# Norm stages of the feed-forwards: block two normalised on ScalarE and transposed among the first products, tails by a third transpose

### Which function is being tuned?

```python
h = tok(x)
h = h + attn0(layernorm(h));  h = h + ffn0(layernorm(h))   # 8 routed experts + 1 shared, silu-gated, F = 384
h = h + attn1(layernorm(h));  h = h + ffn1(layernorm(h))   # 3 routed + 1 shared, silu-gated, F = 384
h = h + attn2(layernorm(h));  h = h + ffn2(layernorm(h))   # attn2 ends in its own gelu feed-forward (one "expert", g2) and a norm
h = h + attn3(layernorm(h));  h = h + ffn3(layernorm(h))   # experts with gelu; own 256 tokens of each core only
```

### Which lines change?

In every norm stage with `split` the doubled copy `twice` is gone: three transposes for each tile (columns 0 to 127, columns 64 to 191, and columns 128 to 191 once more over partitions 0 to 63) stand in place of two. In f0, f1, g2 and f2 (`apart=True`) the second block goes another way. Its rows are normalised by ScalarE (Identity with a scale and an offset, the offset being -mean * rstd from VectorE and GpSimd) where they were normalised by VectorE; its transposes stand in TensorE's order behind the first product of the experts, and the split of the router's weights stands behind the first block's low parts. The optional `tails` is used by no stage. Blank lines are left out here.

```diff
         pool.tensor_tensor(rstd[:, tiles], variance[:, tiles], k.minus_half[:, tiles], ALU.pow).then_inc(rstd_ready, 1)
-def norm_stage(phase, k, name, src, router=None, normalise=True, split=False, tiles=TILES, ready=()):
+def norm_stage(phase, k, name, src, router=None, normalise=True, split=False, tiles=TILES, ready=(), tails=None, banks_read=None, apart=False):
...
     stats, moments = sb("stats", [P, tiles, 6]), sb("moments", [P, tiles, 2])
     variance, rstd = sb("variance", [P, tiles]), sb("rstd", [P, tiles])
     psT = banks(k, 4, 2, KC)
+    apart = apart and blocks == 2
+    if apart and normalise:
+        minus_mean, offset = sb("minus_mean", [P, tpb]), sb("offset", [P, tpb])
+        second_ready = sem("second_ready")
     own_sem, moments_ready, rstd_ready, xn_ready, transposed, xnT_ready, low_ready = (
         sem("own"), sem("moments_ready"), sem("rstd_ready"), sem("xn_ready"), sem("transposed"), sem("xnT_ready"), sem("low_ready"))
     xn = k.xn if normalise else src
-    if split:
-        twice, twice_ready = sb("twice", [P, tiles, 2, TAIL]), sem("twice_ready")
+    copies = 3 if tails else 2
+    if tails:
+        tail_twice, tail_low = tails
     if R:
         KR, CR = (KP, 1) if R.hidden else (P, 2)
...
     def gpsimd(pool):
         if normalise:
             inverse_roots(pool, k, rstd, variance, blocks, tpb, moments_ready, rstd_ready)
+        if normalise and apart:
+            pool.wait_ge(rstd_ready, 2)
+            pool.tensor_tensor(offset[:, :], minus_mean[:, :], rstd[:, tpb:2 * tpb], ALU.mult).then_inc(rstd_ready, 1)
     steps_done = {"moments": 0, "rows": 0}
...
             last = dve.bn_aggr(moments[:, t, :], stats[:, t, :])
         own.step(last)
         tiles_of = slice(g * tpb, (g + 1) * tpb)
+        if apart and g == 1:
+            dve.tensor_scalar(minus_mean[:, :], moments[:, tiles_of, 0], -1.0, None, ALU.mult)
         dve.tensor_scalar(variance[:, tiles_of], moments[:, tiles_of, 1], LN_EPS, None, ALU.add).then_inc(moments_ready, 1)
         steps_done["moments"] = g + 1
...
         if normalise:
             for g in range(steps_done["moments"], blocks):
                 moments_of(dve, g)
-            for g in range(steps_done["rows"], blocks):
+            for g in range(steps_done["rows"], 1 if apart else blocks):
                 rows_of(dve, g)
             own = stage.norm_own
-        if R and R.shared:
-            own.step(dve.memset(k.comb[:, E, :], 1.0))
-        if R:
+
+        def router_parts():
+            if R.shared:
+                own.step(dve.memset(k.comb[:, E, :], 1.0))
             dve.wait_ge(router_in, 16 * loads)
             weights = w1 if R.hidden else wr
             if EP > E:
                 own.step(dve.memset(wr[:, :, E:EP], 0.0))
             own.step(dve.tensor_scalar(w_high, weights[:, :, :], *SAME))
             dve.tensor_tensor(w_low, weights[:, :, :], w_high.bitcast(F32), ALU.subtract).then_inc(w_split, 1)
+
+        if R and not apart:
+            router_parts()
         if split:
             for g in range(blocks):
                 cols = slice(g * block, (g + 1) * block)
-                dve.wait_ge(xnT_ready, 2 * g + 1)
+                dve.wait_ge(xnT_ready, copies * g + 1)
                 dve.tensor_tensor(k.x_low[:, cols], psT[:, g % 2, 0, 0:block], k.x_high[:, cols].bitcast(F32), ALU.subtract)
-                dve.wait_ge(xnT_ready, 2 * g + 2)
+                dve.wait_ge(xnT_ready, copies * g + copies)
+                if tails:
+                    dve.tensor_tensor(tail_low[0:TAIL, cols], psT[0:TAIL, g % 2, 1, 0:block], k.x_tail[0:TAIL, cols].bitcast(F32),
+                                      ALU.subtract)
                 dve.tensor_tensor(k.x_tail[TAIL:P, cols], psT[TAIL:P, g % 2, 1, 0:block], k.x_tail[TAIL:P, cols].bitcast(F32),
                                   ALU.subtract).then_inc(low_ready, 1)
+                if R and apart and g == 0:
+                    router_parts()
     def route_vector(dve):
...
             own.step(instruction)
             yield
+    def turn(pe, g):
+        if not normalise:
+            for signal, value in ready[g:g + 1]:
+                pe.wait_ge(signal, value)
+        if g == 0 and banks_read:
+            pe.wait_ge(*banks_read)
+        if g >= 2:
+            pe.wait_ge(low_ready if split else xnT_ready, g - 1)
+        for t in range(tpb):
+            tile, cols = g * tpb + t, slice(t * P, (t + 1) * P)
+            if normalise and apart and g == 1:
+                pe.wait_ge(second_ready, t + 1)
+            elif normalise:
+                pe.wait_ge(xn_ready, tile + 1)
+            if split:
+
+                pe.transpose(psT[:, g % 2, 0, cols], xn[:, tile, 0:P], k.ident[:, :])
+                pe.transpose(psT[:, g % 2, 1, cols], xn[:, tile, TAIL:D], k.ident[:, :])
+                last = pe.transpose(psT[0:TAIL, g % 2, 1, cols], xn[:, tile, P:D], k.ident[:, :])
+            else:
+                for j in range(KC):
+                    last = pe.transpose(psT[0:KP, g % 2, j, cols], xn[:, tile, j * KP:(j + 1) * KP], k.ident[:, :])
+        last.then_inc(transposed, 1)
+
     def tensor(pe):
-        for g in range(blocks):
-            if not normalise:
-                for signal, value in ready[g:g + 1]:
-                    pe.wait_ge(signal, value)
-            if g >= 2:
-                pe.wait_ge(low_ready if split else xnT_ready, g - 1)
-            if split:
-                pe.wait_ge(twice_ready, g + 1)
-            for t in range(tpb):
-                tile, cols = g * tpb + t, slice(t * P, (t + 1) * P)
-                if normalise:
-                    pe.wait_ge(xn_ready, tile + 1)
-                if split:
-                    pe.transpose(psT[:, g % 2, 0, cols], xn[:, tile, 0:P], k.ident[:, :])
-                    last = pe.transpose(psT[:, g % 2, 1, cols], twice[:, tile].rearrange("p a b -> p (a b)"), k.ident[:, :])
-                else:
-                    for j in range(KC):
-                        last = pe.transpose(psT[0:KP, g % 2, j, cols], xn[:, tile, j * KP:(j + 1) * KP], k.ident[:, :])
-            last.then_inc(transposed, 1)
+        for g in range(1 if apart else blocks):
+            turn(pe, g)
     def route_tensor(pe):
...
         last.then_inc(logits_ready, 1)
     def scalar(act):
-        if split:
-
-            for g in range(blocks):
-                if normalise:
-                    act.wait_ge(xn_ready, (g + 1) * tpb)
-                else:
-                    for signal, value in ready[g:g + 1]:
-                        act.wait_ge(signal, value)
-                tail = xn[:, g * tpb:(g + 1) * tpb, P:D].unsqueeze(2)
-                act.activation(twice[:, g * tpb:(g + 1) * tpb], tail.to_broadcast([P, tpb, 2, TAIL]), ACT.Copy).then_inc(twice_ready, 1)
         for g in range(blocks):
+            if apart and normalise and g == 1:
+                act.wait_ge(rstd_ready, 3)
+                for t in range(tpb):
+                    act.activation(xn[:, tpb + t, :], src[:, tpb + t, :], ACT.Identity, scale=rstd[:, tpb + t:tpb + t + 1],
+                                   bias=offset[:, t:t + 1]).then_inc(second_ready, 1)
             act.wait_ge(transposed, g + 1)
             cols = slice(g * block, (g + 1) * block)
             if split:
                 act.activation(k.x_high[:, cols], psT[:, g % 2, 0, 0:block], ACT.Copy).then_inc(xnT_ready, 1)
                 act.activation(k.x_tail[:, cols], psT[:, g % 2, 1, 0:block], ACT.Copy).then_inc(xnT_ready, 1)
+                if tails:
+                    act.activation(tail_twice[:, cols], psT[:, g % 2, 1, 0:block], ACT.Copy).then_inc(xnT_ready, 1)
             else:
                 act.activation(k.xnT[:, :, cols], psT[0:KP, g % 2, :, 0:block], ACT.Copy).then_inc(xnT_ready, 1)
...
     stage = Stage(sync=sync, vector=vector, tensor=tensor, scalar=scalar, gpsimd=gpsimd)
     stage.turned = low_ready if split else xnT_ready
+    stage.second_block = (lambda pe: turn(pe, 1)) if apart else None
     stage.done = ((stage.turned, blocks),)
     stage.router = Stage(tensor=route_tensor, scalar=route_scalar, vector=route_vector) if R else None
...
                     last = split_product(pe, psA[:, slot + part, 0:block], wa_high[:, e2], wa_low[:, e2], k,
                                          slice(part * F + f * P, part * F + (f + 1) * P), slice(b * block, (b + 1) * block))
                 last.then_inc(features, 1)
+                if e == 0 and b == 0 and f == 0 and norm.second_block:
+                    norm.second_block(pe)
             if e == 0 and b == 0 and weighted:
                 norm.router.tensor(pe)
...
                 pool.idle_vector, pool.first_block = attention.anchor_columns, lambda dve: norm.moments_of(dve, 0)
                 run(nc, [attention.setup, pool, attention.split, norm, attention, f0_weights.first_loads()])
             with Phase(nc, "") as phase:
```

(8 more changed lines are left out.)

### What does the profiler show before the change?

The page is one execution under the profiler, slowest core; times in us unless marked ns, Lnnn a source line. Parts: engine busy times, 40 slices in busy tenths (PEclk is TensorE's granted clock), DMA queues, the critical chain, the costliest instruction groups (busy, mean ns, idle before and its releaser), DMA issues. The chain is left out here.

```text
span 1070.7 us, 12990 instructions; the slowest of 8 cores (1061.4 to 1070.7 us)
## 1 busy us (share of the span) xinstructions
PE 866.6 (81%) x4240; PEld 686.2 (64%) x4240; DVE 719.7 (67%) x1713; ACT 485.0 (45%) x715; POOL 373.4 (35%) x504
## 2 busy tenths in 40 slices
PE   3688888778999997897899698948992777763896
PEld 3656666467888886556788558837882523332885
DVE  4677664457667676235756573687998589886796
ACT  2238777442333332203332331534552278893773
POOL 2128777573454430404340050043521122244220
PEclk9758999969999999798999799968996756565899
DMA  5211112020112000501000500030102000001340
GB/s 120 52 37 31 30 30 82 1 82 30 52 43 70 12 1 1 169 0 41 1 1 1 122 0 1 1 81 28 42 1 102 2 1 1 1 1 27 138 156 30
DMA packets 23795, 43.38 MB, mean 41 GB/s; under 512 B 10704, under 2 KB 15184, under 8 KB 23728
## 3 DMA queue, kind: packets, MB, share of 16 engines
q1 hardware_dynamic: 23728, 42.55, 14.0%
HBM read 37.60 MB, written 0.20 MB: 35 GB/s over the span
## 5 line engine op out<-in xcount | busy, mean ns | idle before, releaser
L838 PE MATMUL psum<-f_wb_split,f_hid_high 128*128 128x384 f32 x440 | 132.8, 367 | 10.7 <-DVE xn L938 8.4
L866 ACT ACTIVATE f_hid_high<-f_hid 128x512 fp32r<-128x512 f32 (+1 forms) x158 | 89.6, 567 | 73.9 <-DVE f_hid L892 70.1
L892 DVE TENSOR_TENSOR f_hid<-f_silu,psum 128x512 f32<-128x512 f32 x78 | 53.6, 688 | 92.4 <-ACT f_silu L858 92.3
L905 DVE TENSOR_TENSOR f_hid_low<-f_hid,f_hid_high 128x512 fp32r<-128x512 f32 (+1 forms) x158 | 103.5, 663 | 17.8 <-ACT f_hid_high L866 15.0
L840 PE MATMUL psum<-f_wb_split,f_hid_low 128*128 128x192 f32 x440 | 111.6, 254 | 0.0
L1367 POOL TENSOR_TENSOR a_expo_low<-po_expo,a_expo_high 128x1024 fp32r<-128x1024 f32 x42 | 100.0, 2411 | 16.7 <-PE psum L1149 8.5
L858 ACT ACTIVATE f_silu<-psum 128x512 f32<-128x512 f32 x78 | 46.7, 599 | 108.4 <-PE psum L320 108.4
L838 PEld LDWEIGHTS psum<-f_wb_split,f_hid_high 128*128 128x128 f32 x440 | 84.4, 192 | 16.4 <-issue 13.7
L840 PEld LDWEIGHTS psum<-f_wb_split,f_hid_low 128*128 128x128 f32 x440 | 85.7, 195 | 1.4
L320 PE MATMUL psum<-x_high,f_wa_high 128*128 128x512 f32 x188 | 77.6, 413 | 10.2 <-DVE f_hid L892 7.7
L938 DVE SCALAR_TENSOR_TENSOR h<-psum,f_weight,h 128x192 f32<-128x192 f32 x208 | 75.0, 412 | 4.1 <-PE psum L840 1.5
(11 more groups left out here) (373 smaller groups left out, 2223.2 us busy)
## 6 DMA issues: line engine op xcount, KB each, us to landing
f_w_wa<-in_f_in SPq DMA_DIRECT2D x21, 768.0 KB, 5.2
f_w_wb<-in_f_out SPq DMA_DIRECT2D x8, 576.0 KB, 6.1
f_w_wb<-in_f_out SPq DMA_DIRECT2D x13, 288.0 KB, 3.4
f_w_wa<-in_f_in SPq DMA_DIRECT2D x8, 256.0 KB, 2.6
po_expo<-in_x SPq DMA_DIRECT2D x2, 768.0 KB, 8.3
a_q<-po_qk_high SPq DMA_DIRECT2D x12, 128.0 KB, 2.4
a_k<-po_qk_high SPq DMA_DIRECT2D x12, 128.0 KB, 2.4
f_w_wb<-in_f_out SPq DMA_DIRECT2D x8, 192.0 KB, 2.3
```

Source lines behind the costliest of these rows:

```text
L838: pe.matmul(psD[:, s % OUT_SLOTS * tpb + t, 0:2 * D], hid_high[:, s % 2, f, cols], wb_split[:, e2, f].rearrange("p a b -> p (a b)"), start ...
L866: act.activation(hid_high[:, s % 2, f, :], hid[:, n % HID_SLOTS, :], ACT.Copy).then_inc(high_ready, 1)
L892: dve.tensor_tensor(hid[:, n % HID_SLOTS, :], silu[:, n % 2, :], psA[:, 2 * (n % 2) + 1, 0:block], ALU.mult).then_inc(chunk_ready, 1)
L905: dve.tensor_tensor(hid_low[:, s % 2, f, :], hid[:, slot, :], hid_high[:, s % 2, f, :].bitcast(F32), ALU.subtract).then_inc(hidden, 1)
```

### How long did it take before?

| | us |
|---|---|
| time, median of 3 runs | 1080.85 (1075.22 to 1089.66) |
| the profiled execution: its time | 1072.54 |
| its span on the slowest core (core 0) | 1070.7, other cores 1061.4 to 1069.1 |
| TensorE matmuls busy | 866.6 (81%) |
| VectorE busy | 719.7 (67%) |
| ScalarE busy | 485.0 (45%) |
| GpSimd busy | 373.4 (35%) |

### Faster or slower?

The kernel now needs 0.7% more time.

The changed kernel took 1084.74 us (median of 20 runs, 1079.95 to 1150.57); the kernel before, on the same chips, 1083.42 us (20 runs, 1070.49 to 1108.36). The medians of all runs hide the difference, because executions with a lower clock on some cores widen both; the ratio of the undisturbed ones is 1.007, with a 95% interval of 1.0041 to 1.0100. On 1080.85 us that is +7.6 us (4.4 to 10.8): a slowdown that is clear of the noise and well within 2%. The profiled execution took 1084.90 us, with a span of 1083.1 us on the slowest core (core 6) and 1071.1 us on the fastest (core 2).

What follows compares the result with a forecast made beforehand. The bound was taken as each feed-forward's start, TensorE idle until block one is turned. Terms 3.7 + 2.5 + 2.5 - 1 - 1.5 = +6.2 us on 1080.85 gave 1087 us, range 1073 to 1098.

Steps and rivals of the forecast that it cites:

- f0 gains nothing at its start: f0's start: first product waits for GpSimd's weight split, not the norm; the new offset step makes it 0.4 us later.
- In f0 the first silu slips by about four microseconds: f0's opening: transposes, block two's copies and table load delay the silu from 227.33 to near 231.5 us; +3.7 us stays.
- f2 +2.5 us: f2's opening: first product about 1 us sooner, but gelu and router wait for block two; +2.5 us.
- g2 +2.5 us: g2's opening: VectorE's addition still stands ahead of the low parts, so start unchanged and gelu later; +2.5 us.
- f1 -1 us: f1's opening: first product near 492.1 instead of 495.84 us, -3.7, of which the late silu gives back 2.7; -1.
- The doubled copies gone from n0, n9 and f3: Norm stages n0, n9 and f3: removing the doubled copies saves about 1.5 us together.
- The way to a real slowdown: Four stages' openings: activation stalls drop the clock to 1.2 GHz, some 5 us more each, near 1107 us; over 2% slower 0.05.

### Why was the prediction right, and what it had not seen?

The forecast was 1087 us, no change by the 2% measure, from a sum of +6.2 us; measured were 1084.74 us and a ratio of 1.007 (1.0041 to 1.010), +7.6 us. The cause of the slowdown is twofold. Block two's transposes were moved behind the first product of each feed-forward, from idle time of TensorE into a stretch where copies, low parts, the first activation, the router and the third product all wait for them. With only these transposes put back ahead of the first product, the cores with a high granted clock (0.86 or more, 12 of 32) took 1066.0 us, as in the kernel before (1065.8) and 8.4 us less than in the changed one (1074.4); its time as a whole was 1.011, since other cores lost clock. And the change moved f0's weights in SBUF by 4032 bytes, to 64 bytes past a multiple of 256, which made 540 matmuls 3% slower, 3.6 us; with the weights of all stages put on multiples of 256 bytes by an unused buffer, and no other edit, the ratio went from 1.007 to 1.0023. With both blocks normalised and transposed together again, which takes back both causes, it was 0.998.

- **f0 gains nothing at its start, since the first product waits for GpSimd's split, and the offset costs it 0.4 us.** Right: the wait was for GpSimd again, and the product came 0.3 us later.
- **In f0 the first silu slips by about four microseconds behind transposes, copies and the table load, the third product needs it, and +3.7 us stay.** Right in mechanism: the silu slipped by 4.2 us and the third product waited 1.47 us for its result. With the weights' place put right, f0 stayed +3.1 us. But the weight that the forecast gave to ScalarE's order was too large. With block two's copies behind the first activation f0 lost only 1.4 us of its excess, as the second silu then waited for the second product; with the transposes ahead of the first product it lost 4.0, in part because TensorE then ran that product at the high clock (2.76 us for ten matmuls in place of 4.19).
- **f2 +2.5 us, since gelu and router wait for block two.** Right: the gelu came 3.0 us later, and the stage was 2.4 us longer on the two cores whose clock kept the high level in g2 and f2.
- **g2 +2.5 us, the start unchanged.** The start was unchanged to 0.01 us. The gelu came 3.6 us later: the transposes ran at 1.2 GHz, 2.42 us, as TensorE had been idle for 4.4 us until the first product. On the two cores that kept the high clock behind them the stage was 2.0 us longer, about the forecast; the median of all eight, +3.4 us, holds six cores whose clock had fallen to 0.81.
- **f1 -1 us: 3.7 won at the start, 2.7 given back.** 3.9 were won and 1.9 given back by the first silu, but the stage was only 0.6 us shorter; where the rest went was not looked into.
- **The doubled copies gone from n0, n9 and f3: -1.5 us.** This step failed. These stages moved by +1.2, -0.8 and +0.5 us, within what they differ by from core to core, and with the blocks together by +1.0, +0.3 and -0.4. What covers the copy there was not traced. Where removing it paid, with the blocks together, was g2 (-2.2 us) and f2 (-1.8 us), where I had given it nothing; in g2 the transposes then came 0.8 us sooner and the granted clock never fell, where before it was 0.50 for 3.4 to 6.8 us.
- **What the sum lacked altogether: the pitch of f0's matmuls**, the time from one start to the next, 0.2267 us before and 0.2333 after, 3.6 us by 540 matmuls. The sum assumed that code which a diff does not touch runs as before. That +7.6 us came so near the forecast's +6.2 is therefore in part luck: put right by these two steps alone the sum would be 6.2 + 3.6 + 1.5 = 11.3 us. The two profiled executions differ by 12.4 us and the ratio of all says 7.6; what makes up that gap stays open.
- **The way to a real slowdown, a clock that falls in each opening, near 1107 us.** It did not happen in the median: of the cores behind the ratio 49 of 128 had a mean clock below 0.86, against 44 of 128 and 29 of 72 in two series of the kernel before. But six of eight cores of the profiled execution had a granted clock of 0.77 over f2 and took up to 4.3 us longer there than the two with 0.90, and the kernel with block two's transposes ahead of the first product, which by its stages should have been close to the kernel before, measured 1.011, with two cores at 0.82 in f0. Whether the order of the work plays a part in this is not settled.

### What carries over to other kernels?

When work is moved behind the first piece of the next stage to let that piece start sooner, ask first what that piece waits for (here GpSimd in f0, VectorE in g2), and then what else stands behind the moved work on every engine's in-order queue: a start that is earlier by 0.7 us was paid with an activation that is later by 3. Idle time ahead of a stage is a free place for transposes, and in f0 and g2 transposes put there also left the clock high for most of the first product; the stage's full stream is not. And when a change adds or removes a buffer, compare the pitch (start to start) of untouched matmuls in the middle of each stage before anything is explained by the change itself.

### What did the runs show of the hardware?

The pitch of matmuls moved with the place in SBUF of the buffer that holds their stationary operand (the weights). For float32r matmuls of 128 x 512, each with its own weight load of 128 columns, at the full granted clock, the start-to-start time was 0.2267 us where the weights began at a multiple of 256 bytes (f0 of the kernel before, f0 with the blocks together, and f0 and f1 with the weights shifted: 0.227 to 0.228 us) and 0.233 us where they began 64 or 128 bytes past one (f0 of the changed kernel, f1 of every kernel but the shifted one). g2 and f2, 64 to 160 bytes past, had 0.233 to 0.237 us, and 0.229 to 0.231 us when shifted, over fewer matmuls. That it is the weight load is inferred from which matmuls changed: those that load `wa`, while the matmuls with the second weights, which load `hid`, stayed at 0.287 us a pair. The rows of the loads themselves had the same mean before and after, 188 ns (core 2, 260 to 420 us), and buffers behind the weights moved with them, so the cause itself is not shown. The Trainium skill, "TensorE: Matmul & The Clock Gate", section "Wait — 56ns, not 53.3ns?", gives 215.7 ns from start to start for back-to-back matmuls of 512 columns at the high clock; these streams lie 11 and 18 ns above it. The skill's "SBUF — State Buffer", section "Operand start alignment", asks for a multiple of the element size and says of its own measurements: "This is about legality, not speed"; every buffer here meets that rule, and the 3% are what the runs add to it.

The fixed price of an opening also depends on what TensorE did before it. Twelve transposes took 1.23 us in f0 and f1 on most cores, and 2.42 us in g2, where the engine had been idle for 4.4 us, had run five matmuls since, and its clock was at the lower of its two levels, 1.2 GHz. Ten matmuls of f0's first product took 4.19 us behind 4.9 us of idle time, and 2.76 us behind twelve transposes and 0.5 us.

The clock fell by pairs of cores to a level between the two: in one execution to 0.81 on cores 0, 1 and 4 to 7 over 680 to 695 us, with 1.00 on cores 2 and 3, and in another to 0.82 in the mean over f0 on cores 2 and 3 alone.
